# A decoder layer on 8 cores: chunk 0's stacked operands copied inside SBUF, 24 feature rows a head, and ScalarE's first steps in another order

### Which function is being tuned?

```python
q, k, v = split_heads(layernorm(x) @ Wqkv.T + b)          # 16 heads, DH = 16
q_prime, q_ls = features(q, proj, is_query=True)          # exp(x.proj - |x|^2/2 - max) + eps, M = 24
k_prime, k_ls = features(k, proj, is_query=False)         # maximum over all keys of a head
global_out_cumsum = einsum('bhnm,bhnm->bhn', q_prime, cumsum(k_prime, axis=-2))
g_scores = einsum('bhmd,bhnd->bhmn', q_prime, k_prime) * SCALE + mask     # window of 128 keys
l_scores = einsum('bhmd,bhnd->bhmn', q, k) * SCALE + mask
...
out = softmax-like combination of l_scores and g_scores, times v, plus the far part
```

### What does the change do?

Chunk 0's queries and keys go from `qkhl` straight to the stacks inside SBUF, six copies for each half of the heads, and are no longer stored to `qk_dram`; the first half of its features likewise from `fhl`. Feature rows of a head in `f_dram` and in the stacks are 24 instead of 32. Two filler counts are lower. `squares(1)` and `squares(3)` of ScalarE come after `qk_high(0)` and `qk_high(2)`. `denominator` writes its product head by head, so that the sum over features reads consecutive elements. `features_high` of a later chunk waits for the copies (chunk 1) or for the stores that are left.

```diff
-FROWS = 3 * MP
+FROWS = 3 * M
-FILLERS = {("x1T", 0): 5, ("s", 1, 0): 8, ("sg", 0, 0): 10, ("s", 2, 0): 8, ("sg", 1, 0): 6, ("sg", 2, 0): 6, ("pT", 1, 1): 6, ("pT", NT - 1, HP - 3): 8, ("pT", NT - 1, HP - 1): 8,
+FILLERS = {("x1T", 0): 5, ("s", 1, 0): 6, ("sg", 0, 0): 5, ("s", 2, 0): 8, ("sg", 1, 0): 6, ("sg", 2, 0): 6, ("pT", 1, 1): 6, ("pT", NT - 1, HP - 3): 8, ("pT", NT - 1, HP - 1): 8,
-    f_dram = nc.dram_tensor("f_dram", [NT, 2, NHALF, 2, P, NG // 2, P], F32, kind="Internal").ap()
+    f_dram = nc.dram_tensor("f_dram", [NT, 2, NHALF, 2, M * HG, NG // 2, P], F32, kind="Internal").ap()
-        ut = sb("ut", [P, NG, M, HG])
+        ut = sb("ut", [P, NG, HG, M])
             def load_dots(c, half):
-                if half == 0:
+                if half == 0 and c:
                     sp.wait_ge(qk_stored[c], 16)
...
+                if c == 0:
+                    wait_evac(sp, "qkT", 0)
+                    for dst, j, parts_ in ((qs[:, hs, :], half, (0, 1, 0)), (ks[:, 0, hs, :], 2 + half, (0, 0, 1))):
+                        for r, s in enumerate(parts_):
+                            sp.dma_start(dst[DH * r:DH * (r + 1), :, :].bitcast(F32), qkhl_of[0][:, j, s, :].bitcast(F32))\
+                              .then_inc(qs_loaded[half], 16)
+                    return
...
-            def store_features(c):
+            def store_features(c, halves=range(NHALF)):
                 wait_evac(sp, "kfT", c)
-                for half in range(NHALF):
+                for half in halves:
...
             def load_features(c, half):
-                sp.wait_ge(f_stored[half], 32 * (c + 1))
+                hs = slice(HP * half, HP * (half + 1))
+                if (c, half) == (0, 0):
+                    wait_evac(sp, "kfT", 0)
+                    for w, dst, parts_ in ((0, qfs[:, hs, :], (0, 1, 0)), (1, kfs[:, 0, hs, :], (0, 0, 1))):
+                        for r, s in enumerate(parts_):
+                            sp.dma_start(dst[M * r:M * (r + 1), :, :].bitcast(F32),
+                                         fhl[0:M * HG, w, half, s, :, :].rearrange("p g n -> p (g n)").bitcast(F32))\
+                              .then_inc(fs_loaded[half], 16)
+                    return
+                sp.wait_ge(f_stored[half], 32 * (c + half))
...
             for t in range(NT):
+                if t == 0:
+                    sp.wait_ge(stacks_cleared, 2)
+                    load_dots(0, 0)
+                    load_dots(0, 1)
+                    continue
                 wait_evac(sp, "qkT", t)
...
-                if t == 1:
-                    sp.wait_ge(stacks_cleared, 2)
-                    load_dots(0, 0)
-                    load_dots(0, 1)
-            store_features(0)
+            store_features(0, [1])
             load_dots(1, 0)
             load_features(0, 0)
             load_features(0, 1)
...
                 if w == 0 and c:
-                    for half in range(NHALF):
-                        act.wait_ge(f_stored[half], 32 * c)
+                    if c == 1:
+                        act.wait_ge(fs_loaded[0], 96)
+                    else:
+                        act.wait_ge(f_stored[0], 32 * (c - 1))
+                    act.wait_ge(f_stored[1], 32 * c)
...
-            squares(1)
             qk_high(0)
             copy_xT("x1T", xT_n, 3)
+            squares(1)
...
+            qk_high(2)
             squares(3)
-            qk_high(2)
...
-                nc.vector.tensor_tensor(ut[:, :, :, :], by_head(bank("u", c)[:, :]), qf[:, c, :, 0:M, :], ALU.mult).then_inc(evac_of("u", c), 1)
+                nc.vector.tensor_tensor(ut[:, :, :, :].rearrange("p g h m -> p g m h"), by_head(bank("u", c)[:, :]), qf[:, c, :, 0:M, :], ALU.mult).then_inc(evac_of("u", c), 1)
-                nc.vector.tensor_reduce(per_head(gsum[:, :]), ut[:, :, :, :].rearrange("p g m h -> p g h m"), AX.X, ALU.add)
+                nc.vector.tensor_reduce(per_head(gsum[:, :]), ut[:, :, :, :], AX.X, ALU.add)
```

More of the change, by code:

```diff
@@ L529, in buffer_free @@
                 for half in range(NHALF):
-                    eng.wait_ge(f_stored[half], 32 * NT)
+                    eng.wait_ge(f_stored[half], 32 * (NT - 1 + half))
                 wait_full(eng, "pv", NT - 1)
@@ L557, in load_dots @@
                       .then_inc(qs_loaded[half], 16)
-            def store_features(c):
+            def store_features(c, halves=range(NHALF)):
                 wait_evac(sp, "kfT", c)
-                for half in range(NHALF):
+                for half in halves:
                     for w in range(2):
                         sp.dma_start(f_dram[c, w, half, :, :, :, :].rearrange("s p g n -> p s (g n)"),
-                                     fhl[:, w, half, :, :, :].rearrange("p s g n -> p s (g n)").bitcast(F32))\
+                                     fhl[0:M * HG, w, half, :, :, :].rearrange("p s g n -> p s (g n)").bitcast(F32))\
@@ L570, in load_features @@
+                sp.wait_ge(f_stored[half], 32 * (c + half))
                 if c:
                     wait_full(sp, "sg", c - 1, H // 4 * (half + 1) - 1)
-                hs = slice(HP * half, HP * (half + 1))
                 for w, dst, pair, single in ((0, qfs[:, hs, :], 0, 2), (1, kfs[:, c % 2, hs, :], 1, 0)):
-                    both, high = dst[MP * pair:MP * (pair + 2), :, :], dst[MP * single:MP * (single + 1), :, :]
-                    src = f_dram[c, w, half, :, :, :, :].rearrange("s (m h) g n -> (s m) (h g n)", m=MP)
+                    both, high = dst[M * pair:M * (pair + 2), :, :], dst[M * single:M * (single + 1), :, :]
+                    src = f_dram[c, w, half, :, :, :, :].rearrange("s (m h) g n -> (s m) (h g n)", m=M)
@@ L576, in load_features @@
                     sp.dma_start(both.bitcast(F32), src).then_inc(fs_loaded[half], 16)
-                    sp.dma_start(high.bitcast(F32), src[0:MP, :]).then_inc(fs_loaded[half], 16)
+                    sp.dma_start(high.bitcast(F32), src[0:M, :]).then_inc(fs_loaded[half], 16)
             for t in range(NT):
@@ L1572, in scores @@
                 if u % (H // 4) == 0:
-                    pe.wait_ge(qs_loaded[u // (H // 4)], 64 * (c + 1))
+                    pe.wait_ge(qs_loaded[u // (H // 4)], 96 + 64 * c)
                 nc.tensor.matmul(dst[:, :], identr[:, :],
@@ L1586, in feature_scores @@
                 if u % (H // 4) == 0:
-                    pe.wait_ge(fs_loaded[u // (H // 4)], 64 * (c + 1))
+                    pe.wait_ge(fs_loaded[u // (H // 4)], (64 if u // (H // 4) else 96) + 64 * c)
                 for i in range(2):
```

### What did one profiled run look like?

One profiled execution on the slowest core, in us unless ns is written; L12 is line 12 of the kernel. 1 busy time (PEld: TensorE's weight loads), 2 busy tenths in 40 slices (PEclk: granted clock), 3 DMA queues, 4 the chain that ended last, 5 costly groups with the idle time before them and its releaser, 6 DMA issues.

```text
span 386.5 us, 6467 instructions; the slowest of 8 cores (380.3 to 386.5 us)
## 1 busy us (share of the span) xinstructions
PE 359.0 (93%) x2374; PEld 305.4 (79%) x2374; DVE 228.2 (59%) x498; ACT 206.7 (53%) x455; POOL 95.5 (25%) x134
## 2 busy tenths in 40 slices
PE   6987797979899889998999999999999999999995
PEld 4475575867776678787999889998898898989985
DVE  4587884586856853975476445664645526364423
ACT  4444666584664625234643456765675656656442
POOL 8522643174354454734421000000000000000000
PEclk9996898999899989998999999999999999999999
DMA  6288899575476110311300001533240413300001
GB/s 138 43 189 186 161 185 238 125 215 140 141 217 190 56 54 2 111 54 54 111 2 1 2 0 56 163 110 109 67 152 2 158 61 109 110 1 2 1 2 54
DMA packets 30737, 36.42 MB, mean 94 GB/s; under 512 B 7401, under 2 KB 26097, under 8 KB 30706
## 3 DMA queue, kind: packets, MB, share of 16 engines
q1 hardware_dynamic: 29872, 34.96, 34.0%
q10 hardware_dynamic: 834, 1.05, 1.0%
HBM read 29.19 MB, written 6.82 MB: 93 GB/s over the span
## 4 chain that ended last, share of the span: by engine, by line
PE 69%; DVE 11%; DMA 7%; ACT 5%; SPq 3%; issue 3%; POOL 2%; POOLq 0%; DVEq 0%
PE bankA L1799 10%; PE bankB L1819 7%; PE bankC L1819 6%; PE bankC L1799 6%; PE bankB L1799 6%; PE bankE L1819 4%; PE bankD L1819 4%; DMA split<-qk_dram 4%; PE bankC L1600 3%; PE bankE L1565 2%; PE bankD L1611 2%; PE bankD L1710 2%; PE bankB L1523 2%; PE bankA L1695 1%; DMA qk_dram<-qkhl 1%
## 5 line engine op out<-in xcount | busy, mean ns | idle before, releaser
L1473 DVE TENSOR_TENSOR hidr<-kf,hidr 128x512 fp32r<-128x512 f32 x64 | 44.5, 695 | 88.4 <-ACT kf L1027 88.2
L764 POOL TENSOR_TENSOR E<-E,GP 128x512 f32<-128x512 f32 (+1 forms) x32 | 37.3, 1171 | 52.5 <-DVE GP L1182 52.2
L1799 PE MATMUL bankA<-qkhl,split 128*128 128x512 f32 (+1 forms) x192 | 44.0, 367 | 0.0
L1025 ACT ACTIVATE hidr<-bankA,b1p 128x512 fp32r<-128x512 f32 (+1 forms) x32 | 20.3, 635 | 37.3 <-PE bankA L1799 37.3
L1799 PEld LDWEIGHTS bankA<-qkhl,split 128*128 128x128 f32 x192 | 31.3, 189 | 4.9 <-issue 0.3
L1819 PEld LDWEIGHTS bankB<-split,hidr 128*128 128x128 f32 x240 | 32.0, 189 | 3.4 <-DVE hidr L1473 1.4
L1819 PE MATMUL bankB<-split,hidr 128*128 128x256 f32 x240 | 33.9, 282 | 0.7 <-DVE hidr L1473 0.7
L1819 PE MATMUL bankC<-split,hidr 128*128 128x256 f32 x240 | 33.9, 282 | 0.0
L997 ACT ACTIVATE GP<-bankC 128x512 f32<-128x512 f32 (+1 forms) x32 | 17.5, 546 | 27.4 <-PE bankC L1600 27.2
L1819 PEld LDWEIGHTS bankC<-split,hidr 128*128 128x128 f32 x240 | 31.0, 191 | 0.1
L1799 PE MATMUL bankC<-qkhl,split 128*128 128x256 f32 (+1 forms) x144 | 29.0, 344 | 0.0
(11 more groups left out here) (324 smaller groups left out, 749.6 us busy)
## 6 DMA issues: line engine op xcount, KB each, us to landing
wraw<-in_w SPq DMA_DIRECT2D x16, 512.0 KB, 3.6
f_dram<-split SPq DMA_DIRECT2D x16, 256.0 KB, 3.4
split<-f_dram SPq DMA_DIRECT2D x16, 256.0 KB, 4.5
qk_tm<-in_w SPq DMA_DIRECT2D x8, 512.0 KB, 3.3
wqkv_sb<-in_w SPq DMA_DIRECT2D x8, 512.0 KB, 3.8
split<-qk_dram SPq DMA_DIRECT2D x16, 128.0 KB, 3.8
split<-f_dram SPq DMA_DIRECT2D x16, 128.0 KB, 4.7
qk_dram<-qkhl SPq DMA_DIRECT2D x2, 512.0 KB, 4.6
```

Of the source, the lines that this page charges most:

```text
L764: nc.gpsimd.tensor_tensor(e, e, GW[:, u % 2, :, 0:slots(c), :], ALU.add).then_inc(p_ready, 1)
L1025: nc.scalar.activation(hidr[:, n % RING, 0, i * w:(i + 1) * w], bank("up", n)[:, i * w:(i + 1) * w], ACT.Relu, bias=b1p[:, e, k:k + 1])
L1473: nc.vector.tensor_tensor(hidr[:, n % RING, 1, :], hid[:, n % RING, :], hidr[:, n % RING, 0, :].bitcast(F32), ALU.subtract).then_inc(hid_s ...
L1799: ins = nc.tensor.matmul(dst[:, o:o + chunks * P], w1p[e % 2][w][:, c, k * P:(k + 1) * P], x3[s][:, c, tokens], start=m == 0, stop=m == le ...
```

### How long did it take before?

| | us |
|---|---|
| three timed runs | 385.09, 388.25, 416.25 |
| median | 388.25 |
| profiled execution: time | 388.21 |
| profiled execution: span of the slowest core | 386.5 |
| spans of the 8 cores | 380.3 to 386.5 |

### What did the forecast say?

Up to about 63 us a chain of short dependent steps across engines and transfer queue bounds, TensorE only from 181 us. 0.3 + 0.8 + 2.8 + 0.8 = 4.7 off 388.2, about 383.5; stated 383.3, range 379.5 to 387.5.

### Did it help?

Run time went down by 0.76%.

| | before | after |
|---|---|---|
| runs | 20 | 20 |
| median us | 387.03 | 383.64 |
| lowest us | 384.79 | 383.18 |
| profiled execution: time | 388.21 | 383.45 |
| profiled execution: span of the slowest core | 386.5 | 381.6 |

The ratio is 0.9924, interval 0.9903 to 0.9944: 0.8% faster, within 2%.

A forecast was written before the change was run, and what follows sets the result against it.

The forecast's parts named there:

- The two waits for loads, 0.3 and 2.8 us, go: TensorE's waits of 2.0 and 2.8 us for stacked queries and keys go; the first is worth only 0.3, the second 2.8.
- The load of chunk 1's keys lands some 5 us sooner, since less is moved: The 10.06 us load lands some 5 us sooner: feature traffic a quarter less, half of chunk 0's features skip the store.
- ScalarE's high part ahead of the square, 0.8 us: Chunk 1's 1.13 us square moves behind the high part; low part and copies start about 1.1 earlier, VectorE keeps perhaps 0.8.
- Five fillers fewer, 0.8 us: Before the first feature scores, ten fillers took 1.91 us and VectorE waited 0.78; with five this wait goes, 0.8 us.
- Denominators, some tenths at most: The denominators' new layout gains some tenths of a us at most; the sum of 4.7 has no term for it.
- Later stages shift along, so 388.2 - 4.7: Later stages move earlier by the whole sum of 4.7 us, taken from 388.2: about 383.5 us.
- The way to slower, six small copies of features that land as late as the large load: Six copies per half land as late as the 10.06 us load; feature scores and ScalarE's high part stand about 3: 391 us.

The follow-up runs named there:

- the four kernels with 32 rows: The kernel before (1), with only the engine work (0.9983), with only the copies (0.9975), and the change with 32 feature rows put back (0.9936); ratios to before.

### Why was the prediction right in its total and wrong in some steps?

The forecast was 383.3 us and the kernel took 383.64, inside the range of 379.5 to 387.5. The main cause of the gain: in the kernel before, some of the eight cores waited for loads of stacked queries, keys or features that landed late, and the slowest core sets the time. The longest load of queries and keys took 6.3 to 10.1 us on the cores before and 5.3 to 6.6 after. With the transfers of the change alone the slowest core fell from 384.9 to 382.9 us on average over executions, two of the 3.0 us that the whole change gives; with the engine work alone (ScalarE's order, fewer fillers, the denominators' layout) it fell to 384.3, and on top of the transfers the engine work gave 0.9 us more.

Point by point:

- *The two waits for loads, 0.3 and 2.8 us, go.* They went: in the profile of before six cores waited 1 us or more for a load, in the profile after one core, for 1.3 us. The mechanism was right. The two waits were read on one core of one execution, though, and two cores of that same profile had waits of 0.3 us or none. What the step describes is a tail over cores, and its price is what the slowest core loses on average. They were also read up to 82 us only: the second slowest core, 0.5 us behind the slowest, waited 1.5 us for chunk 3's features at 114 us. In the profiles of the four kernels with 32 rows 4 of 32 cores waited there 1 us or more, in those with 24 rows none. So the change acts beyond the first seven slices of the span, where it was said to act.
- *The load of chunk 1's keys lands some 5 us sooner, since less is moved.* The size was about right, the reason in part wrong. The longest load of queries and keys fell from 10.1 us on the slowest core before to 5.3 to 6.6 on the cores after. The copies do this: with them alone it was 5.1 to 6.1. The feature traffic, a quarter less, does not: with the 24 rows alone it still was 7.4 to 9.6.
- *ScalarE's high part ahead of the square, 0.8 us.* From the first square to the first high part took 2.6 to 3.3 us before and 1.6 to 2.2 after, 0.9 less at the median core. To the maxima of the keys it took 16.8 to 17.7 and then 16.1 to 16.8, so VectorE kept 0.5 us at the median core, about half of it and not 0.8.
- *Five fillers fewer, 0.8 us.* This step failed. The wait of VectorE behind the fillers went, but on a core that waits for no load the feature scores started at 50.7 us before and 49.6 after, and chunk 0's steps ended at 61.5 and 61.4. The chain on such a core does not run through the fillers: from 49 to 51 us it is VectorE's low part of the features and a row of maxima, from 51 to 61 mostly ScalarE's exponentials and copies, with the same starts before and after. On a core with a late feature load fewer fillers can only lengthen the wait: with the engine work alone TensorE stood 3.5 us before the feature scores of one core. No run had the fillers alone.
- *Denominators, some tenths at most.* Nothing in the two operations: the product, now with a strided output, went from 557 to 843 ns, the sum, now over consecutive elements, from 852 to 553.
- *Later stages shift along, so 388.2 - 4.7.* The two profiled executions do differ by 4.9 us in span (386.5 and 381.6). But the profile of before came from an execution near the slow end: its 388.2 us stand in a range that begins at 384.8, with a median of 387.0. On average the slowest core gave 3.0 us, not 4.7; the forecast time came close because a start that was too high and a sum that was too large made up for each other.
- *The way to slower, six small copies of features that land as late as the large load,* did not come: in the kernel after no core waited for a copy. The profile gives no landing times for these six at 24 rows; with the copies alone, at 32 rows, they landed in 4.0 us at the median and 4.9 at the longest. The twelve copies of queries and keys, 64 KB each, landed in 2.6 us at the median, where the kernel before had a 512 KB store of 4.94 us and then a load of 5.68 in its chain.

The Trainium skill, page "DMA: Bandwidth & Descriptors", section "Anatomy of one DMA", puts most of a transfer's fixed time, for transfers that GpSimd issues, on the receipt of the last write, and names HBM as the heaviest target. These transfers are SyncE's. Their times, 2.6 us inside SBUF and 4.94 us for the store to DRAM, point the same way, but the sizes are 64 and 512 KB, so no run here tells the target from the size.

What stays open: why a load is late on one core and not on its neighbour in the same execution. The experiments show that the copies shorten the longest loads of queries and keys, not what the transfers of a late core wait for. Open too is how the engine work earns its 0.6 to 1.3 us on the slowest core. In the profile after three of the eight cores had a granted clock of 1.00 from 170 to 184 us, where all eight before and the other five after had 0.88, and these three ended at 378.1 to 379.5 us, the others at 381.1 to 381.6; no run ties this to the engine work.

### What carries over to other kernels?

When all cores run one program and the slowest sets the time, read every core's waits, not those of the slowest alone: a wait that some cores lack is a tail, its price is the mean of the slowest core over executions, and the core without it shows what the rest of the change is worth. Read them over the whole span: here one slow core lost its time up to 61 us and another behind a wait at 114. A removed wait pays only up to the next engine that has the chain; on the undisturbed core that was ScalarE, and five fillers less bought nothing up to 62 us. Two changes that each look like noise alone may still be needed together when each takes away a different wait and the slowest core is the one that has either.

### What did the runs show of the hardware?

A late load can cost more than the wait. Core 3 of the kernel before waited 2.6 us for its features, and then the granted clock fell. Stretches of core 3 before (us, TensorE, its weight loads, VectorE, ScalarE, GpSimd busy with counts; granted clock, DMA share, GB/s), then the same stretches of core 0 before:

```profile
50.00:54.00 4.00, 1.39 (x9) 1.02 (x8) 1.30 (x4) 1.02 (x4) 0.00 (x0) 0.99 1.01 233
54.00:58.00 4.00, 4.00 (x21) 3.68 (x19) 2.93 (x9) 3.23 (x12) 1.69 (x3) 0.58 1.07 243
```

```profile
50.00:54.00 4.00, 3.17 (x23) 2.63 (x23) 3.11 (x8) 2.87 (x11) 1.46 (x2) 1.00 1.06 218
54.00:58.00 4.00, 3.20 (x29) 2.55 (x28) 3.30 (x9) 3.42 (x14) 1.47 (x3) 1.00 1.03 335
```

After 1.39 us of work in four, core 3 had 0.58, most of the next stretch at 1.2 GHz instead of 2.4, and was busy all of it with 21 matmuls where core 0 did 29 in 3.20 us. The Trainium skill, page "TensorE: Matmul & The Clock Gate", section "HAM oscillation", tells of a kernel whose waits for transfers bring the slow clock back; this trace agrees, with 0.58 behind the wait of 2.6 us. The same order stands on core 7 of the kernel before, behind its wait of 1.5 us that ended at 115 us (the same columns; then core 0 before):

```profile
116.00:120.00 4.00, 3.46 (x30) 2.90 (x28) 1.42 (x4) 1.19 (x2) 2.49 (x2) 0.62 1.03 275
120.00:124.00 4.00, 3.95 (x18) 3.24 (x18) 1.19 (x3) 0.77 (x2) 0.00 (x0) 0.53 0.04 15
```

```profile
116.00:120.00 4.00, 3.74 (x30) 2.89 (x29) 2.06 (x5) 1.20 (x4) 1.43 (x2) 1.00 0.36 123
120.00:124.00 4.00, 3.22 (x19) 1.92 (x18) 3.20 (x6) 2.77 (x6) 1.66 (x2) 1.00 0.13 32
```

Not every such wait is followed by it, and it comes without one: with the copies alone one core waited 1.3 us at the same place and its clock stayed 1.00 up to 128 us, and core 0 before, which waited for no load there, had 0.57 and 0.58 from 132 to 140 us. That the clock widens the tail fits the spans: over the executions of before the cores whose mean clock was 0.97 or less took 385.6 us on average, the others 381.4.
